# A twelve-stage decoder on one core: zero products left out of the expert sums, and most of the residual norm behind experts made inside the expert stage

### What does this kernel compute?

```python
x = _layernorm(x + stage(x))    # (x - m) / sqrt(var + 1e-5), over the 256 features, twelve times
```

```python
out = sum_e combine[:, e] * (silu(x @ gate_e) * (x @ up_e)) @ down_e      # f0, f2, f3
y = softmax(rms(q) @ rms(k).T * 8 ** -0.5) @ v                            # x1, a head
```

### What was edited?

Four things are done. A closing stage no longer opens a Block: it is put on a list, `G.owed`, and the next norm's SyncE clears its semaphores inside the norm's Block; the norm's own semaphores are made once and counted on. In a norm of all groups VectorE normalises group 3, tiles are handed to TensorE one by one, and TensorE turns group 3 before group 2. In an expert stage the products with zeros go (the first real product of a bank opens it, the last closes it), and blocks 0 to 2 are normalised, turned (or, in f3, stored) within the steps of the following block; the norm behind it has group 3 alone. In x1 twelve of the value products move into the attention phase, and `v_swap` comes tile by tile for these.

```diff
 class Stage:
     def __exit__(self, *a):
         if self.sems and a[0] is None:
-            with self.nc.Block() as block:
-                @block.sync
-                def _(sp):
-                    for s in self.sems:
-                        sp.sem_clear(s)
+            if self.owed is None:
...
+            else:
+                self.owed.append(self)

 def residual_norm
+        groups = (LAST,) if tag in EXPERTS else tuple(range(NBLK))
+        whole = len(groups) == NBLK
+                def normalise_last():
+                    dve.wait_ge(scaled, nth(LAST))
+                    for t in range(LAST * W, TILES):
+                        dve.tensor_scalar(G.x_tok[:, t, :], G.x_tok[:, t, :], rstd[:, t:t + 1], shift[:, t:t + 1],
+                                          ALU.mult, ALU.add).then_inc(last_normed, 1)
...
+                scales(LAST)
+                normalise_last()
+                    for g in (0, 1, LAST, 2) if whole else groups:
                         keep(g)
...
+                    if whole:
+                        turn(0, turned)
+                        turn(1, turned)
+                    turn(LAST, last_turned)
+                    if whole:
+                        turn(2, turned)
+                @block.sync
+                def _(sp):
+                    for stage in G.owed:
+                        stage.clear(sp)

 def gated_experts
+        ended = lambda i, place: i // FT - 1 if i >= FT and i % FT == place else None
...
+                    b = ended(i, 10)
+                    if out is not None and b is not None:
+                        sp.wait_ge(normed, b + 1)
+                        sp.dma_start(out[:, b * TPB:(b + 1) * TPB, :], G.x_tok[:, b * TPB:(b + 1) * TPB, :]).then_inc(out_sent, 16)
...
-                        for h in range(2):
-                            pe.matmul(py[b % 2][:, 2 * h:2 * h + 2, :], G.zero[0:1, 0:P], G.zero[0:1, 0:BLK],
-                                      start=True, stop=False, skip_group_check=True)
                     pe.wait_ge(hid_done, i + 1)
                     for t in range(TPB):
                         last = pe.matmul(py[b % 2][:, t, :], hidden[u][:, t * P:(t + 1) * P], w_out[v][:, :],
-                                         start=False, stop=False, skip_group_check=True)
+                                         start=(j == 0 and t % 2 == 0), stop=(j == FT - 1), skip_group_check=True)
                     last.then_inc(down_made, 1)
-                    if j == FT - 1:
-                        for h in range(2):
-                            last = pe.matmul(py[b % 2][:, 2 * h:2 * h + 2, :], G.zero[0:1, 0:P], G.zero[0:1, 0:BLK],
-                                             start=False, stop=True, skip_group_check=True)
-                        last.then_inc(y_made, 1)
+                def turn_group(b):
+                    pe.wait_ge(normed, b + 1)
...
                 for i in range(2, N):
                     up(i)
                     down(i - 1)
+                    b = ended(i, 8)
+                    if out is None and b is not None:
+                        turn_group(b)
...
                     act.activation(act_g[i % 2][:, :], pg[i % 2][:, :], ACT.Silu).then_inc(silu_done, 1)
+                    if ended(i, 4) is not None:
+                        act.wait_ge(var_ready, i // FT)
+                        act.activation(std[:, :], var[:, :], ACT.Sqrt, bias=eps[:, 0:1], scale=1.0 / D).then_inc(std_ready, 1)
+                    b = ended(i, 6)
+                    if b is not None:
+                        act.wait_ge(scaled, b + 1)
+                        for k, t in enumerate(tiles(b)):
+                            last = act.activation(G.x_tok[:, t, :], G.x_tok[:, t, :], ACT.Identity,
+                                                  bias=shift[:, k:k + 1], scale=rstd[:, k:k + 1])
+                        last.then_inc(normed, 1)
...
-                    if i % FT == 2 and i >= FT:
+                    if ended(i, 2) is not None:
                         add_y(i // FT - 1)
+                    if ended(i, 3) is not None:
+                        spread(i // FT - 1)
+                    if ended(i, 5) is not None:
+                        scales(i // FT - 1)
+                    b = ended(i, 9)
+                    if out is None and b is not None:
+                        dve.wait_ge(turned_x, b + 1)
...

 def rms_heads_attention
+    EARLY = TPB
+        late_v = lambda t: pO[t % 2][:, 1, D:2 * D]
...
-                    for t in range(b * TPB, (b + 1) * TPB):
-                        value(t)
+                    if b == 0:
+                        for t in range(EARLY):
+                            value(t)
                     sums(b)
...
                 for t in range(TILES):
                     if t + 1 < TILES:
                         score(t + 1)
+                    if t + EARLY < TILES:
+                        value(t + EARLY)
                     attend(t)
```

More of the change, by code:

```diff
@@ L173, in residual_norm @@
         pT = [st.ps(f"pT{g}", [P, KC, BLK]) for g in range(NBLK)]
[L174 to L175 removed]
+        dve_step, var_ready, std_ready, scaled, normed, last_normed, turned, last_turned, stored = G.norm_sems
+        out_stored = G.out_stored
+        LAST = NBLK - 1
+        groups = (LAST,) if tag in EXPERTS else tuple(range(NBLK))
+        whole = len(groups) == NBLK
+        each, tile_base, last_base, turn_base, last_turn = G.roots, G.tiles_normed, G.norms * W, G.groups_turned, G.norms
+        nth = lambda g: each + groups.index(g) + 1
         of = lambda g: slice(g * W, (g + 1) * W)
@@ L259, in _ @@
                 def _(sp):
[L260 to L263, removed]
+                    for g in (0, 1, LAST, 2) if whole else groups:
+                        if g == LAST:
+                            for stage in G.owed:
+                                stage.clear(sp)
+                            sp.wait_ge(last_normed, last_base + W)
+                        else:
+                            sp.wait_ge(normed, tile_base + (g + 1) * W)
+                        sp.dma_start(out[:, of(g), :], G.x_tok[:, of(g), :]).then_inc(out_stored, 16)
+                    sp.wait_ge(out_stored, len(groups) * 16)
+    for stage in G.owed:
+        stage.sem_ctx.close()
+    G.owed.clear()
+    G.norms += 1
+    G.roots += len(groups)
+    if whole:
+        G.tiles_normed += LAST * W
+        G.groups_turned += LAST
 def tile_logits(nc, G, st, gate, width, logits):
@@ L404, in owned @@
             return cut
+        group_stats, eps = st.sb("group_stats", [P, TPB, 6]), st.sb("eps", [P, 1])
+        mean2, gap, var, std, rstd, shift = (st.sb(m, [P, TPB]) for m in ("mean2", "gap", "var", "std", "rstd", "shift"))
+        var_ready, std_ready, scaled, normed, turned_x, kept_low, kept_high, out_sent = (
+            st.sem(m) for m in ("var_ready", "std_ready", "scaled", "normed", "turned_x", "kept_low", "kept_high", "out_sent"))
+        tiles = lambda b: range(b * TPB, (b + 1) * TPB)
+        ended = lambda i, place: i // FT - 1 if i >= FT and i % FT == place else None
         scale_need, so_far = [], [0] * DEEP
@@ L3222, in decoder @@
         G.summary = st.sb("summary", [BATCH, D])
+        G.owed, G.norms, G.norm_steps, G.roots, G.tiles_normed, G.groups_turned = [], 0, 0, 0, 0, 0
+        G.norm_sems = [st.sem(m) for m in ("step", "var_ready", "std_ready", "scaled", "normed", "last_normed", "turned", "last_turned",
+                                           "stored")]
+        G.out_stored = st.sem("out_stored")
         if "a0" not in STAGES:
```

206 lines of the change are left out of this document (136 added, 70 removed).

### What did one profiled run look like?

One profiled execution on the slowest core, in us unless ns is written; L12 is line 12 of the kernel. 1 busy time (PEld: TensorE's weight loads), 2 busy tenths in 40 slices (PEclk: granted clock), 3 DMA queues, 4 the chain that ended last, 5 costly groups with the idle time before them and its releaser, 6 DMA issues. The chain is left out here.

```text
span 5565.8 us, 84302 instructions
## 1 busy us (share of the span) xinstructions
PE 4982.3 (90%) x33752; PEld 3264.5 (59%) x33752; DVE 3126.6 (56%) x5592; ACT 2018.3 (36%) x2778; POOL 856.1 (15%) x1240
## 2 busy tenths in 40 slices
PE   8349998699999999998988999995999997799898
PEld 5135554366666666665656777774555554455554
DVE  7862223778888888874424666665222226666323
ACT  3211112556565566653224454543111111333211
POOL 3210000244353525340200000000000002100000
PEclk7569998799999999998689999996999998799899
DMA  2114442121212121211000000000433431000133
GB/s 61 28 38 123 124 124 74 42 60 49 62 49 62 42 59 51 57 40 44 26 20 21 15 9 16 11 1 13 130 124 123 123 119 31 32 24 25 54 121 107
DMA packets 384625, 325.03 MB, mean 58 GB/s; under 512 B 238355, under 2 KB 279448, under 8 KB 383182
## 3 DMA queue, kind: packets, MB, share of 16 engines
q1 hardware_dynamic: 384238, 319.64, 19.8%
HBM read 284.54 MB, written 30.63 MB: 57 GB/s over the span
## 5 line engine op out<-in xcount | busy, mean ns | idle before, releaser
L559 DVE TENSOR_TENSOR f_act_g<-f_act_g,f_pu 128x512 f32<-128x512 f32 x288 | 197.9, 687 | 1092.5 <-ACT f_act_g L527 1092.5
L527 ACT ACTIVATE f_act_g<-f_pg 128x512 f32<-128x512 f32 x288 | 171.9, 597 | 1367.8 <-PE f_pu L481 1367.8
L2833 DVE SCALAR_TENSOR_TENSOR g_y<-a_f,a_cw,g_y 128x504 f32<-128x504 f32 x714 | 490.0, 728 | 213.0 <-ACT g_y L2694 207.4
L498 PE MATMUL f_py<-f_w_out,f_hidden 128*128 128x256 f32 x2304 | 551.1, 382 | 9.2 <-DVE f_hidden L564 9.2
L498 PEld LDWEIGHTS f_py<-f_w_out,f_hidden 128*128 128x128 f32 x2304 | 439.8, 191 | 196.1 <-issue 140.1
L481 PE MATMUL f_pg<-g_xT,f_w_in 128*128 128x512 f32 x1152 | 549.2, 599 | 0.0
L481 PE MATMUL f_pu<-g_xT,f_w_in 128*128 128x512 f32 x1152 | 542.2, 593 | 0.0
L2996 PE MATMUL a_f<-g_xT,a_w 128*128 128x512 f32 x952 | 449.2, 616 | 21.0 <-DVE g_y L2833 15.2
L481 PEld LDWEIGHTS f_pu<-g_xT,f_w_in 128*128 128x128 f32 x1152 | 219.7, 191 | 277.3 <-issue 277.3
L2996 PEld LDWEIGHTS a_f<-g_xT,a_w 128*128 128x128 f32 x952 | 181.3, 196 | 233.8 <-issue 223.8
L481 PEld LDWEIGHTS f_pg<-g_xT,f_w_in 128*128 128x128 f32 x1152 | 220.7, 192 | 163.2 <-issue 148.8
(11 more groups left out here) (485 smaller groups left out, 8985.6 us busy)
## 6 DMA issues: line engine op xcount, KB each, us to landing
f_w_in<-in_f_in_w SPq DMA_DIRECT2D x288, 256.0 KB, 2.9
f_w_out<-in_f_out_w SPq DMA_DIRECT2D x288, 128.0 KB, 2.0
f_scale<-f_comb SPq DMA_DIRECT2D x280, 128.0 KB, 3.1
f_scale<-f_comb SPq DMA_DIRECT2D x76, 256.0 KB, 3.3
a_c_row<-c_rows SPq DMA_DIRECT2D x128, 128.0 KB, 3.0
a_w<-in_a_w SPq DMA_DIRECT2D x16, 512.0 KB, 4.0
n_blocks<-a_N SPq DMA_DIRECT2D x256, 32.0 KB, 1.6
a_Nd<-n_blocks SPq DMA_DIRECT2D x64, 128.0 KB, 2.3
```

Of the source, the lines that this page charges most:

```text
L498: last = pe.matmul(py[b % 2][:, t, :], hidden[u][:, t * P:(t + 1) * P], w_out[v][:, :], start=False, stop=False, skip_group_check=True)
L559: dve.tensor_tensor(act_g[u][:, :], act_g[u][:, :], pu[u][:, :], ALU.mult).then_inc(gated, 1)
L2833: last = dve.scalar_tensor_tensor(out, v3(front(n, j)[:, :], SEQ)[:, :, 0:SEQ - back_by], cw[(n // NBLK) % 2][:, j, TAPS - 1 - back_by:TAP ...
```

### How fast was the old version?

| what | before |
|---|---|
| median of three runs | 5563.9 us |
| profiled execution | 5567.5 us, its span 5565.8 us |
| PE busy | 4982.3 us (90%) |
| DVE busy | 3126.6 us (56%) |
| ACT busy | 2018.3 us (36%) |
| POOL busy | 856.1 us (15%) |
| mean granted TensorE clock | 0.918 |

### What happened to the run time?

The kernel now needs 2.3% less time.

The changed kernel takes 5436.3 us (median of 4 runs, 5432.9 to 5445.1), the kernel before 5565.5 in the same session: ratio 0.977, interval 0.975 to 0.979. The forecast was 5449 (5421 to 5474). The profiled execution took 5439.2 us (span 5437.1, mean granted clock 0.926), 128.3 less than the one of before.

What follows compares the result with a forecast made beforehand. TensorE was taken to bound the expert stages, with idle gaps and short norm chains between stages. Terms -31.6 - 23.9 - 31.8 - 43.6 + 6.5 + 9.5 = -114.9 us took 5563.9 to 5449 us, range 5421 to 5474.

Steps and rivals of the forecast that it cites:

- Products of zeros: Expert stages: removing the matmuls with zeros that open and close each block's sums saves 43.6 us.
- Clears: Gaps between stages: SyncE clearing semaphores beside the norm's work saves 31.6 us, leaving 0.30 us a gap.
- Cover in the expert loop: Expert loop: norm work other than transposes fits idle room and costs nothing; failure costs up to 5.16 us a norm.
- rival (b): Expert loop: norms show through, stalling TensorE one step at nine places, 46 us, total 5495; chance 0.05.
- The eight transposes: Expert loops of f0 and f2: each set adds 1.09 us to TensorE's full queue, six sets 6.5 us.
- Norms behind experts: Behind f0, f2, f3: one group left; 5.5 us instead of 16.97 after f0 and f2; together 31.8 us saved.
- Whole norms: Nine whole norms: VectorE normalising group 3 ends each 2.65 us earlier, 23.9 us saved.
- x1's values: Stage x1: projection 11.9 us less, attention 21.4 more for twelve value products at clock 0.50; net +9.5 us.
- Rival (a): x1's attention phase gets its higher clock back: 26.7 us less than forecast, 5422; chance 0.07.
- sign of being wrong: x1's attention phase: the prediction would be wrong if tiles ran at the other clock level than 0.50.
- a3, x3 and the six stages: Stages whose code is unchanged: predicted to change by 0 us.

Runs made afterwards that it cites:

- e_norm_order: Changed kernel with whole norms in the old order, ScalarE normalising all four groups, turned and kept 0, 1, 2, 3: 5455.8 us.
- e_early2: e_fill with two tiles of values instead of four made ahead of x1's attention phase, so 14 of 16 tiles have a value product: 5442.1 us.
- e_sizes_late: Changed kernel with VectorE's two sums of weight sizes for f1 moved behind tiles 13 and 14 of x1's attention phase: 5440.9 us.
- e_zeros_back: Changed kernel with the products of zeros put back in the expert stages, two before and two behind each of 12 blocks: 5478.3 us.
- e_fill: e_sizes_late with the value product made three times over in tile 0 of x1's attention phase: 5447.9 us.

### Why was the prediction right, and where its steps were off?

- **Products of zeros**: right (43.6 predicted, 43.63 by putting them back). That even the decimal fits is chance: f0 alone differs by 0.5 between the two profiles of the changed kernel.
- **Clears**: right. A gap is 0.33 us in the mean where 0.30 was taken, and putting back the half that belongs to the stages costs 26.3.
- **Cover in the expert loop**: right. All steps of the three loops are 5.16 us but the first few of each and the six with transposes; rival (b) did not occur. The eight transposes add 0.88 us, not 1.09: their row (1.04 here) runs 0.16 into the next product. The Trainium skill, page "TensorE: Matmul & The Clock Gate", section "Part 4: PE-mode transpose", gives some 275 ns as the duration of one, beside a measurement in bfloat16; by that figure eight would be an estimated 2.2 us. The trace agrees with it as the length of one: in the loop each float32 transpose lasts 0.272 to 0.273 us. But they start 0.11 us apart, so the length of one is not its price in a full queue, and the prediction was wrong to read the two as a contradiction.
- **Norms behind experts**: 6.18 instead of 5.5 us. At the clock of that place (0.50) the eight transposes take 1.97 us from 899.73 on, longer than the four tensor_scalars that feed them, so the last ends 1.1 after the last tensor_scalar (901.70 against 900.64), not 0.45.
- **Whole norms**: 28.0 instead of 23.9. Group 2's copy is last, as predicted; but e_norm_order gives 1.3 us of each norm to the handing over by tiles, which the prediction did not price apart from VectorE's group. The size was off because of the clock: in seven of the nine norms it rose before the last sixteen transposes were through (13.5 to 13.7 us), and in the other two, where it rose only at their end or behind it, the norm is 14.6, near the predicted 14.3. Why it rises earlier in some is open.
- **x1's values**: this term failed, +9.5 predicted (-1.8 to +21.4), -4.6 measured here and -8.5 in the mean over the profiles. The failing step reads: "I take the lower clock, because that is what the stretch has." The attention phase was to grow by 21.4 and grew by 5.0. With the values beside the score the clock did rise, in two stretches of 17.1 and 13.7 us; there a tile takes 4.09 instead of 7.47, because the 128 products of attend fall from 3.60 to 2.05 as well. Rival (a) named the rise but let attend keep its time and gave it 0.07; the prediction's own list has it as a sign of being wrong. That a stretch was at 0.50 told what its old work earned, not what the new work would. The projection phase went the way that was worked out, but by 9.6 us (78.2 -> 68.6) instead of 11.9: the first block without values takes 12.49 (12.4 predicted), and later the clock fell to 0.50 for 6.8 us at a place where it had been 1.00.
- **a3, x3 and the six stages** were costed at nothing. Their code is the same, and most of the difference moves with the place where the clock falls (a3 165.8 to 176.2, a1 1651.7 to 1669.0 in the profiles here). x0 is an exception: its 2.0 us less came in all eleven profiles of changed kernels (120.4 to 120.5, against 122.5 in both of before), whatever its clock. At its start VectorE and GpSimd each have one long tensor_scalar, begun 0.1 us apart. Before, GpSimd's came first and VectorE's took 6.56 us; now VectorE's comes first and takes 1.30, while the scan behind it takes 7.73 instead of 4.49. So this part came with the change, and the prediction had put it at nothing; why it matters which of the two begins first is not shown. Kernel before first, then the changed kernel:

```profile
217.24 5.56 POOL L916 TENSOR_SCALAR x_wtab<-x_wtab,x_wu 128x2080 f32<-128x2080 f32 x1
217.34 6.56 DVE L989 TENSOR_SCALAR x_wtab<-x_wtab,x_wu 128x2080 f32<-128x2080 f32 x1
```

```profile
210.81 1.30 DVE L1112 TENSOR_SCALAR x_wtab<-x_wtab,x_wu 128x2080 f32<-128x2080 f32 x1
210.92 6.62 POOL L1039 TENSOR_SCALAR x_wtab<-x_wtab,x_wu 128x2080 f32<-128x2080 f32 x1
```

- **The total** came out 13 us under the forecast, and x1's term alone is off by 14.1. The other misses nearly cancel (whole norms and expert stages 5.9 better; gaps, short norms and untouched stages 7.0 worse), which is luck. The range reached down to 5421 for the sake of rival (a).

### What carries over to other kernels?

In the expert loops, an instruction taken out of the queue that is always full was worth its own time; those put into queues with room cost nothing, because TensorE did not come to wait for them. Before moving matmuls into a stretch that runs at the lower clock, price it at both levels with everything in it rescaled by measured rows, since the added work can earn the higher one. And before a difference in an untouched stage is explained, the same kernel should be profiled again, or one whose edit lies elsewhere.

### What did the runs show of the hardware that was not expected?

- The small products gain from the higher clock nearly as the large do: 128 of 64x9, four side by side, take 3.60 us at 0.50 and 2.05 at 1.00 (1.8 times). The rows of a value product start 0.43 and 0.22 us apart (2.0 times).
- In x1's attention phase TensorE stands still now and then, inside a tile's products or ahead of its score, up to 1.7 us at a time, with no other engine to wait for. It does so 49 times in the ten kernels with the new order: 43 times at 1.00, and six times across a fall of the clock or within 2.1 us behind it, so not at 1.00 only, as the expectation of e_early2 had it. In the three profiles that are at 0.50 throughout there is none. The waits of TensorE in the attention phase of e_early2, and the transfers of queue q8 in it (packets, MB, share):

```profile
PE x_pO L1715 <- issue: 2.6, 5, 1.3
PE x_pS L1695 <- issue: 2.2, 3, 0.8
```

```profile
q8 instruction: 20, 0.33, 1.6%
```

The traces point to the supply of instructions. Counted over all of TensorE's instructions, the 49 places lie whole multiples of 256 apart within each run, to within one; q8 moves instructions in packets of 16 KB, one for each 256 of TensorE's (270 for 69,360 in the changed kernel); and each standstill ends 1.2 to 1.6 us after such a packet has landed. A tile's rows give an estimate of why it shows at 1.00: 256 instructions are some 3.1 us of work there (337 in 4.09 us) and 5.8 us at 0.50 (332 in 7.47), while the packets start at least 3.3 us apart. No run tried another supply.

Some falls of the clock follow such a standstill (in e_sizes_late one of 1.35 us ends 1.6 us before the fall), but not every standstill is followed by one: in e_zeros_back the clock stays at 1.00 for 32 us behind one of 1.23.

- One kernel's runs spread with the clock that they were granted: the five of e_fill go from 5429.3 us at 0.930 to 5458.6 at 0.922.
